# A fused decoder layer: softmax tiles turned by 32x32 block transposes on VectorE and SBUF-to-SBUF transfers

### What is the reference?

```python
c_kv = _lin(hidden_states, W_DKV_w, W_DKV_b)                 # 512 -> 128
k = _lin(c_kv, W_UK_w, W_UK_b).reshape(b, s, H, D)
v = _lin(c_kv, W_UV_w, W_UV_b).reshape(b, s, H, D)
c_q = _lin(hidden_states, W_DQ_w, W_DQ_b)                    # 512 -> 384
q = _lin(c_q, W_UQ_w, W_UQ_b).reshape(b, s, H, D)
scores = jnp.einsum('bqhd,bkhd->bhqk', q, k) * scale
probs = jax.nn.softmax(scores, axis=-1)
attn = jnp.einsum('bhqk,bkhd->bqhd', probs, v).reshape(b, s, H * D)
output = _lin(attn, W_O_w, W_O_b)
...
x = x + _L0_attn_ref(_layernorm(x, axis=-1), ...)
x = x + _L0_xattn_ref(_layernorm(x, axis=-1), ctx_1024, ...)
x = x + _L0_ffn_ref(_layernorm(x, axis=-1), ...)
```

### What was edited?

VectorE transposes the normalized tile in blocks of 32x32 into `blocks` in SBUF (`flip`). When the four tiles of a unit are there, SyncE issues 16 transfers of 32 partitions x 2 KB that carry the blocks to their partitions, into the low half of pT. ScalarE copies it into the high half (128x2048, rounding), and GpSimd subtracts the high half from it in place. The tokens of a query product are taken in another order (in `latent`), so that the columns come out right. ScalarE now normalizes two of the four tiles. The value product works on unit u-2 instead of u-1, the output tiles on u-3, with four output banks and a smaller mixT. The semaphore that counted all of this is split into several; the loading of head weights moves into the same iterations, and the kernel is built with a scratch area of 8192 for dynamic transfers.

```diff
-        pT = sb("pT", [P, 2, 2, QT, S], F32R, mid)
-        mixT = sb("mixT", [P, 2, 2, 2, S], F32R, mid)
+        pT = sb("pT", [P, 2, 2, QT * S], F32R, mid)
+        mixT = sb("mixT", [P, 2, 2, S], F32R, mid)
+        blocks = sb("blocks", [P, 2, QUADS, QT, QT * BLK], F32, mid)
...
-            def lap(pair, another=True):
-
-                sp.wait_ge(att_product, splits["F", 4, 0] + PER_LAP * (pair - 1))
-                load_head(2 * pair + 1)
-
-                with sp.Fori((pair - 1) * FILL, (pair - 1) * FILL + FILL) as i:
+            def iteration(u, lap):
+                if has(u):
+                    sp.wait_ge(flipped, QT * u + QT + lap * (QT * LAP))
+                    hold(sp, v_product, u - 1 + lap * LAP)
+                    for k in range(QUADS):
+                        rows_of = slice(BLK * k, BLK * (k + 1))
+                        for a in range(QUADS):
+                            sp.dma_start(
+                                f32(pT[rows_of, u % 2, 1, a * S:(a + 1) * S]),
+                                blocks[BLK * a:BLK * (a + 1), u % 2, k].rearrange("p c f -> p (c f)"),
+                            ).then_inc(flip_moved[u % 2], 16)
+                if fold_of(u) and fold_of(u) in (("M", 0), ("N", 1)):
+                    h = 2 * (u // LAP + lap + 1) + 1 + (fold_of(u)[0] == "N")
+                    if not isinstance(h, int) or h < H:
+                        sp.wait_ge(f_product, fold_no(u, lap))
+                        load_head(h)
+                if has(u) and u < UNITS - LAP:
+                    i = u + lap * LAP
                     sp.dma_start(sorted_dram[bass.ds(i * P, P), :], zero_rows[:]).then_inc(zeroed, 16)
-                if another:
-                    sp.wait_ge(att_product, splits["F", 6, 0] + PER_LAP * (pair - 1))
-                    load_head(2 * pair + 2)
-
-            with sp.Fori(1, LAPS - 1) as pair:
-                lap(pair)
-            lap(LAPS - 1, another=False)
-
-
-            sp.wait_ge(att_product, splits["Q", UNITS - 1, 0])
+
+            laps(sp, iteration, {}, loops=UNITS // LAP - 3)
...
+                tiles = lap * (QT * LAP)
+
+                def normalize(s):
+                    n = QT * (u + 1) + s
+                    pool.wait_ge(rowinv_ready, n + 1 + tiles)
+                    pool.sem_inc(probs_begun, 1)
+                    pool.tensor_scalar(probs[:, s, :], probs[:, s, :], rowinv[:, n % 8:n % 8 + 1], None,
+                                       ALU.mult).then_inc(probs_pool, 1)
+
+                if has(u + 1):
+                    normalize(0)
+                    normalize(1)
+                if has(u - 1):
+                    part = pT[:, (u - 1) % 2]
+                    pool.wait_ge(flip_high, u + lap * LAP)
+                    pool.tensor_tensor(part[:, 1, :], f32(part[:, 1, :]), f32(part[:, 0, :]),
+                                       ALU.subtract).then_inc(flip_low, 1)
                 for s in range(QT):
-                    if has(u + 1):
-                        n = QT * (u + 1) + s
-                        pool.wait_ge(rowinv_ready, n + 1 + lap * (QT * LAP))
-                        pool.sem_inc(probs_begun, 1)
-                        pool.tensor_scalar(probs[:, s, :], probs[:, s, :], rowinv[:, n % 8:n % 8 + 1], None,
-                                           ALU.mult).then_inc(probs_ready, 1)
-                    if outs_of(u, s) and outs_of(u, s)[0] >= (LAPS - 1) * B and u >= UNITS - LAP:
-
-                        bb, i = outs_of(u, s)
...
+                def exponent(s):
+                    n = QT * (u + 1) + s
+                    act.wait_ge(negmax_ready, n + 1 + tiles)
+                    if n >= QT:
+                        act.wait_ge(flipped, n - QT + 1 + tiles)
+                    act.activation(probs[:, s, :], bank[s % 2][:], ACT.Exp, bias=negmax[:, n % 8:n % 8 + 1],
+                                   accum_out=rowsum[:, n % 8:n % 8 + 1]).then_inc(exp_done, 1)
+
+                def normalize(unit, s):
+                    n = QT * unit + s
+                    act.wait_ge(rowinv_ready, n + 1 + tiles)
+                    copy(probs[:, s, :], probs[:, s, :], rowinv[:, n % 8:n % 8 + 1]).then_inc(probs_act, 1)
+
                 for s in range(QT):
-                    if has(u):
-                        act.wait_ge(att_product, split_no("T", u, s, lap))
-                        copy(pT[:, u % 2, 0, :, s * P:(s + 1) * P],
-                             bank[2 + s % 2][:].rearrange("p (k c) -> p k c", k=QT)).then_inc(att_high, 1)
+                    if s == 0 and has(u - 3):
+                        w = u - 3
+                        act.wait_ge(v_product, w + 1 + lap * LAP)
+                        copy(mixT[:, w % 2, 0, :], bank[5][:]).then_inc(v_high, 1)
                     if has(u + 1):
-                        n = QT * (u + 1) + s
-                        act.wait_ge(negmax_ready, n + 1 + tiles)
-
-                        act.activation(probs[:, s, :], bank[s % 2][:], ACT.Exp, bias=negmax[:, n % 8:n % 8 + 1],
-                                       accum_out=rowsum[:, n % 8:n % 8 + 1]).then_inc(exp_done, 1)
-                    if s == 2 and has(u + 2):
+                        exponent(s)
+                    if s == 0 and has(u):
+                        normalize(u, 3)
+                    if s == 1 and has(u + 2):
                         q = u + 2
-                        act.wait_ge(att_product, split_no("Q", q, 0, lap))
+                        act.wait_ge(q_product, q + 1 + lap * LAP)
                         act.activation(qT[:, q % 2, 0, :], bank[4][:], ACT.Identity,
-                                       bias=qb_now[:, q % 2:q % 2 + 1]).then_inc(att_high, 1)
+                                       bias=qb_now[:, q % 2:q % 2 + 1]).then_inc(q_high, 1)
+                    if s == 2 and has(u - 1):
+                        act.wait_ge(flip_moved[(u - 1) % 2], slot_wait(u - 1, lap, 16 * QUADS * QUADS))
+                        copy(pT[:, (u - 1) % 2, 0, :], f32(pT[:, (u - 1) % 2, 1, :])).then_inc(flip_high, 1)
+                    if s == 3 and has(u + 1):
+                        normalize(u + 1, 2)
                     if s == 3 and fold_of(u):
                         kind, j = fold_of(u)
-                        act.wait_ge(att_product, split_no("F", u, 0, lap))
-                        fold_high_part(kind, j, (u // LAP + lap + 1) % 2, bank[4]).then_inc(att_high, 1)
-                    if s == 3 and has(u - 1):
-                        v = u - 1
-                        act.wait_ge(att_product, split_no("V", v, 0, lap))
-                        copy(mixT[:, v // 2 % 2, v % 2, 0, :], bank[5][:]).then_inc(att_high, 1)
+                        act.wait_ge(f_product, fold_no(u, lap))
+                        fold_high_part(kind, j, (u // LAP + lap + 1) % 2, bank[4]).then_inc(f_high, 1)
...
-                q, v = u + 2, u - 1
+                q, w = u + 2, u - 3
+
+                def flip(n):
+                    unit, s = n // QT, n % QT
+                    if s < 2:
+                        dve.wait_ge(probs_pool, 2 * unit + s + 1 + 2 * LAP * lap)
+                    else:
+                        dve.wait_ge(probs_act, 2 * unit + s - 1 + 2 * LAP * lap)
+                    if unit >= 2 and s == 0:
+                        dve.wait_ge(flip_moved[unit % 2], slot_wait(unit - 2, lap, 16 * QUADS * QUADS))
+                    dve.transpose(blocks[:, unit % 2, :, :, BLK * s:BLK * (s + 1)].rearrange("p b c j -> p c b j"),
+                                  probs[:, s, :]).then_inc(flipped, 1)
+
                 for s in range(QT):
                     n = QT * (u + 1) + s
+                    if s == 0 and has(w):
+                        dve.wait_ge(v_high, w + 1 + lap * LAP)
+                        low(mixT[:, w % 2, 1, :], bank[5][:], mixT[:, w % 2, 0, :]).then_inc(v_split, 1)
                     if has((n - 1) // QT):
                         invert(n - 1, lap)
                     if has(u + 1):
                         dve.wait_ge(scores_ready, n + 1 + tiles)
                         dve.tensor_reduce(negmax[:, n % 8:n % 8 + 1], bank[s % 2][:], AX.X, ALU.max,
                                           negate=True).then_inc(negmax_ready, 1)
-                    if has(u):
-                        dve.wait_ge(att_high, split_no("T", u, s, lap))
-                        low(pT[:, u % 2, 1, :, s * P:(s + 1) * P], bank[2 + s % 2][:].rearrange("p (k c) -> p k c", k=QT),
-                            pT[:, u % 2, 0, :, s * P:(s + 1) * P]).then_inc(att_split, 1)
-                    if s == 2 and has(q):
-                        dve.wait_ge(att_high, split_no("Q", q, 0, lap))
-                        low_bias(qT[:, q % 2, 1, :], bank[4][:], qb_now[:, q % 2:q % 2 + 1], qT[:, q % 2, 0, :]).then_inc(att_split, 1)
+                    if has((n - 2) // QT):
+                        flip(n - 2)
+                    if s == 1 and has(q):
```

(161 more changed lines are left out.)

10 lines of the change are left out of this document (4 added, 6 removed).

### What did one profiled run look like?

One profiled execution on the slowest core, in us unless ns is written; L12 is line 12 of the kernel. 1 busy time (PEld: TensorE's weight loads), 2 busy tenths in 40 slices (PEclk: granted clock), 3 DMA queues, 4 the chain that ended last, 5 costly groups with the idle time before them and its releaser, 6 DMA issues.

```text
span 1565.2 us, 24752 instructions
## 1 busy us (share of the span) xinstructions
PE 1480.8 (95%) x7820; PEld 1254.2 (80%) x7821; DVE 888.5 (57%) x1825; ACT 678.5 (43%) x1426; POOL 605.7 (39%) x449
## 2 busy tenths in 40 slices
PE   5889999999999999999999987898999999999996
PEld 4768888888888878888888875778899888888995
DVE  5646666666666666666666667755533232323554
ACT  3345455554554554545545544433323444434221
POOL 0045454444544544545444661102452222331332
PEclk9999999999999999999999998997999999999998
DMA  4000202001002020010020000012451443342453
GB/s 165 16 1 7 78 1 70 16 0 69 15 2 82 0 69 15 0 69 15 0 69 1 23 26 13 1 56 83 155 196 55 165 142 136 123 179 84 147 161 108
DMA packets 39819, 102.20 MB, mean 65 GB/s; under 512 B 5760, under 2 KB 5760, under 8 KB 38368
## 3 DMA queue, kind: packets, MB, share of 16 engines
q1 hardware_dynamic: 24368, 48.54, 9.2%
q0 software_dynamic: 10080, 42.61, 7.8%
q10 hardware_dynamic: 5328, 10.49, 1.8%
HBM read 56.53 MB, written 36.70 MB: 60 GB/s over the span
## 4 chain that ended last, share of the span: by engine, by line
PE 72%; DMA 7%; DVE 7%; ACT 6%; issue 4%; POOL 1%; ACTq 1%; DVEq 0%; POOLq 0%; SPq 0%
PE bank L268 20%; PE bank L270 19%; PE bank L269 19%; PE bank L1303 6%; DMA picked<-sorted_rows,choice_row 4%; DMA rows<-sorted_rows 3%; DVE qT L901 2%; PE bank L1439 1%; ACT qT L735 1%; PE bank L1231 1%; ACT probs L730 1%; PE bank L1403 1%; PE bank L1224 1%; PE bank L1228 1%; DVE xnT L898 1%
## 5 line engine op out<-in xcount | busy, mean ns | idle before, releaser
L596 POOL TENSOR_SCALAR probs<-probs,rowinv 128x512 f32<-128x512 f32 x256 | 400.7, 1565 | 441.3 <-DVE rowinv L945 439.3
L683 ACT ACTIVATE pT<-bank 128x512 fp32r<-128x512 f32 x272 | 162.4, 598 | 364.1 <-PE bank L1303 354.9
L898 DVE SCALAR_TENSOR_TENSOR pT<-bank,pT 128x512 fp32r<-128x512 f32 x272 | 186.8, 687 | 63.6 <-ACT pT L683 63.5
L956 DVE TENSOR_REDUCE negmax<-bank 128x1 f32<-128x512 f32 x256 | 174.7, 682 | 60.2 <-PE bank L270 60.1
L730 ACT ACTIVATE probs<-bank,negmax 128x512 f32<-128x512 f32 x256 | 175.4, 685 | 36.2 <-DVE negmax L956 36.2
L268 PE MATMUL bank<-ew,xT 128*128 128x352 f32 (+1 forms) x544 | 182.3, 335 | 1.8 <-DVE xT L898 1.5
L270 PE MATMUL bank<-ew,xT 128*128 128x352 f32 (+1 forms) x544 | 176.5, 324 | 0.0
L269 PE MATMUL bank<-ew,xT 128*128 128x352 f32 (+1 forms) x544 | 176.2, 324 | 0.0
L1303 PEld LDWEIGHTS bank<-ident,probs 128*128 128x128 f32 x1024 | 127.6, 140 | 34.3
L1303 PE MATMUL bank<-ident,probs 128*128 128x128 f32 x1024 | 153.5, 272 | 0.0
L983 DVE TENSOR_TENSOR resid<-resid,bank 128x512 f32<-128x512 f32 x128 | 88.0, 688 | 95.3 <-PE bank L270 95.3
(11 more groups left out here) (198 smaller groups left out, 3113.0 us busy)
## 6 DMA issues: line engine op xcount, KB each, us to landing
sorted_rows<-zero_rows SPq DMA_DIRECT2D x56, 256.0 KB, 3.6
ew_raw<-gate_up_w POOLq DMA_DIRECT2D x10, 1408.0 KB, 6.1
pack<-heads_w SPq DMA_DIRECT2D x16, 576.0 KB, 4.1
rows<-sorted_rows SPq DMA_DIRECT2D x36, 256.0 KB
sorted_rows<-y_out ACTq DMA_DIRECT2D x36, 256.0 KB, 2.1
rows<-xn SPq DMA_DIRECT2D x32, 256.0 KB
ew_raw<-down_w POOLq DMA_DIRECT2D x20, 256.0 KB, 6.6
resid<-x SPq DMA_DIRECT2D x4, 1024.0 KB, 10.9
```

Source lines behind the costliest of these rows:

```text
L596: pool.tensor_scalar(probs[:, s, :], probs[:, s, :], rowinv[:, n % 8:n % 8 + 1], None, ALU.mult).then_inc(probs_ready, 1)
L683: return act.activation(dst, src, ACT.Copy, scale=scale)
L898: return dve.scalar_tensor_tensor(dst, src, scale, f32(hi), ALU.mult, ALU.subtract)
L956: dve.tensor_reduce(negmax[:, n % 8:n % 8 + 1], bank[s % 2][:], AX.X, ALU.max, negate=True).then_inc(negmax_ready, 1)
```

### How long did it take before?

| | before |
|---|---|
| device time | 1568.42 us |
| profiled execution's span | 1565.2 us |
| TensorE matmul busy, whole span | 1480.8 us (95%) |
| 400 to 500 us: PE, DVE, ACT, POOL busy | 99.08, 65.76, 51.12, 47.08 us |
| granted clock in that stretch | 1.00 |
| softmax tiles in 300 to 800 us | 153 (pT subtractions on DVE) |
| 900 to 1000 us: PE busy, granted clock | 82.48 us, 0.91 |
| row maximum, one tile (DVE) | 682 ns |
| pT subtraction, one tile (DVE) | 687 ns |
| pT copy from PSUM, one tile (ACT) | 598 ns |
| exponent, one tile (ACT) | 685 ns |

### Did it help?

The edit cost 3.3% of the run time.

The kernel after takes 1619.36 us (median of 4 runs, 1614.7 to 1623.63) against 1567.97 us before: a ratio of 1.0327, 95% interval 1.0298 to 1.0356. It is 3.3% slower, where 5% faster had been forecast. The profiled execution has a span of 1617.5 us.

What follows compares the result with a forecast made beforehand. TensorE was taken to bound the attention stage. 1568 us less 88 gained over 64 units, plus 10 at both ends, gave 1490 us, 8 in 10 between 1455 and 1545.

Steps and rivals of the forecast that it cites:

- TensorE was the limit before, and lost work: In the attention stage TensorE is the limit, busy 99.08 of 100 us; removing four block transposes saves 1.76 us a unit.
- the new work of the other engines fits: In a unit of attention, GpSimd 8.2 us, ScalarE about 7.8 and VectorE about 9.2 must fit into 11.3 us.
- the term of the transfers: Per unit of attention, sixteen transfers at 332 ns of issue, the last landing 2.9 us after its own: 7.9 us.
- the right ring: Around pT in attention: transfers, copy (at most 2.4), subtraction (5.1), products 4.9 us into next iteration: 15.4 us against 16.2.
- the price at which it turns slower: Attention loop over 27 us per two units, from transfers about 0.9 us each or slow transposes: 1605 us; chance slower 0.14.
- the ends: At both ends of the attention, the deeper lag costs about 10 us of thinly filled TensorE.
- the gain in the middle: Over the attention's 64 units, from 13.07 to 11.7 us each: 64 x 1.37 = 88 us gained.
- The clock: In the attention, gaps on TensorE could lower its granted clock too; no size was given.

### Why was the prediction wrong?

**The main cause.** The sixteen transfers of a unit are issued one behind the other on one queue, and each holds it for 0.63 us whatever it carries. They take 10.0 us, 11.5 until the last has landed (15 x 0.63 and 2.0). This sits in a ring that has to come round once in two units: transfers, copy, subtraction, value product, and back to the same half of pT. The numbers that show it: the attention (first to last exponent) took 839.4 us with sixteen transfers, 742.6 us with the same megabyte a unit in eight or in four, and 744.7 us with none at all; with sixteen of half the size it still took 828.4 us. Before the change it took 814.5 us. In whole times: 1619 us with sixteen, 1521 with four. The four and the eight leave every block in its own partitions, and sixteen transfers that do so were not run; but the time on the queue was the same for each transfer in both kinds, 0.61 to 0.63 us. TensorE feels it at a place further on: ScalarE's copy waits for the transfers, the high and low part of mixT stand behind it, and TensorE waited 35.4 us for mixT from 300 to 800 us with sixteen transfers, 3.8 with four. A third buffer for the blocks, or another order of the copy on ScalarE, was not tried, so how much of the loss such a change would save is open.

**Right: TensorE was the limit before, and lost work.** The transposes were taken off the limiting engine, and with fewer transfers the gain is there: 11.7 us a unit had been reckoned from rows of 300 to 800 us. With four transfers 169 tiles pass in these 500 us, which is 11.8 us a unit; over the whole attention it is 742.6 / 63.75 (255 tiles from the first exponent to the last), 11.65 us. With four transfers TensorE is busy 95.8% of the middle of the attention.

**Right: the new work of the other engines fits.** A transposition of 128x512 in blocks takes 702 ns on VectorE, the copy of 128x2048 1.91 us, the subtraction 4.57 us (2.4 and 5.1 had been reckoned at most). With the transfers alone taken out, the engines' new work runs in 744.7 us.

**Wrong: the term of the transfers.** It said 16 issues of 332 ns and a landing, 7.9 us. The 332 ns were read from a store of 256 KB from SBUF to DRAM in the kernel before; a move from SBUF to SBUF took 591 ns on the same queue, plus 0.04 us to the next. The fifteen steps up to the last issue took 9.5 us where 5.0 had been put, and the landing 2.0 where 2.9 had been put (the fastest of that store). The term came to 11.5 us, 3.6 more. The prediction had found the right ring and reckoned 15.4 us used of 16.2 up to the value product. With the measured sizes it is 11.5 + 2.0 + 4.6 = 18.1 us, 1.9 too many, and another 0.9 passes before the product starts. The ring as traced takes 24.7 us for two units (from 514.53 to 539.27, with only the tail of one folding of weights in it), against 21.9, paced by TensorE, in such a stretch with four transfers. The rings that start next take 25.0, 24.8, 26.7 and 27.4 us, the last with a folding in it. The mean over the attention is 2 x 839.4 / 63.75 = 26.3 us, against 23.3 (2 x 11.65) with four transfers. So the ring as traced is 2.9 us too long (24.74 against 21.88), and the mean 3.0. Apart from the transfers it holds 24.7 - 11.5 = 13.2 us, which leaves 21.9 - 13.2 = 8.7 us for them, an estimate. The 7.9 us of the prediction would just have fitted, the 6.7 of eight transfers did, and 11.5 did not: the size of this one term decided the sign.

The trace before had a nearer row, which was not used: in its last part the same queue issues 32 moves of 256 KB from SBUF to SBUF, far apart from each other.

```profile
L548 SPq DMA_DIRECT2D rows<-xn x32: 485/486/539, 1061.7 to 1533.3; - x32
```

With 0.485 us the prediction's own sum is 15 x 0.485 + 2.9 = 10.2 us of transfers, and 10.2 + 2.4 + 5.1 = 17.7 us against the 16.2 that it had. An estimate, but it would have said that the ring does not fit.

**Wrong: the price at which it turns slower.** The prediction asked for 0.9 us a transfer or a ring of 27 us. 0.63 us were enough. A ring of 26.3 us against 25.6 before (2 x 814.5 / 63.75) makes 24.9 us of the 52.3 that the profiled executions differ by; 30.9 us come before and behind the attention, and the experts took 3.5 less.

**A wait that looks like a cause.** In the trace after TensorE waits for the head weights that queue behind the transfers (8.2 us in four waits before its weight loads, 300 to 800 us). With these loads issued from ScalarE the waits were gone and the kernel took 1621.5 us, no less than 1619.4.

**Too small: the ends.** 10 us had been put down for the deeper lag. From the last exponent to the first product of the second attention it took 17.3 us before, 37.5 after, 29.6 with no transfers. So about 12 us of the 20.2 come without any transfer, with the lag and its longer path (transpose, copy, subtraction), and about 8 with the transfers. Another 6.8 us pass between there and the first expert; with four transfers it is 6.5, so the transfers are not the reason. The order of the last iterations may be, but that was not tried. The 3.9 us at the start appear in some variants and not in others (0.8 with no transfers, 0.1 with half the bytes) and are not explained.

**Too large: the gain in the middle.** 13.07 us a unit was read from 300 to 800 us, but 814.5 / 63.75 = 12.78 is the mean over the attention before. Against 11.65 that is 72 us, not 88. Together with the ends this explains why the kernel with four transfers stands at 1521 us and not at 1490: 16 us less in the middle, 12 more at the ends (22.1 instead of 10), and 2.8 in the experts, which have one tile of 6.9 us more.

**The clock.** The prediction said that gaps on TensorE could lower its granted clock, and put no price on it. From 300 to 400 us the granted clock was 0.92 with TensorE busy 86.7 us of 100, against 1.00 at 99.1 before; from 600 to 700 it was 1.00 at 87.8. So the lower clock came with gaps, but not with all of them. Over 300 to 800 us it was 0.97, and 1.00 with four transfers. An estimate of its price: 3% of the 440 us that TensorE was busy there is 13 us in 500, so about 22 us of the attention's 839.4 if all of it lay on the path. It is not needed to explain why the ring is too long: from 514 to 541 us products start 0.23 us apart, as before, and the ring takes 24.7 us all the same.

### What carries over to other kernels?

Price a transfer by its issue on the queue as well as by its bytes, and take the price from a transfer of the same kind (a store to DRAM said 332 ns, a move from SBUF to SBUF in the same trace 486, and the new moves took 591): here sixteen small ones held the queue for 10.0 us a unit, four with the same bytes for 2.4. Then add up the ring of each buffer that is written by a transfer: how long from one writing to the next, against the time that the limiting engine needs for as many units. Where it goes over, an engine that has just been relieved stands idle; below it, the transfers cost nothing that was measured here (742.6 us with four or eight, 744.7 with none). Then look at what stands behind the waiting instruction on its engine: here TensorE waited for mixT, which is made from a unit whose transfers had long landed.

The Trainium skill, "DMA: Bandwidth & Descriptors", Rules for kernel authors, advises one 128-partition transfer in place of two to disjoint partition halves. The runs agree for the queue: one move over 128 partitions held it for 0.61 us, and each of two over 64 for 0.62, though the attention took 742.6 us either way. But that form does not make this rearrangement: it carried the blocks to other places than the attention needs, and a form in few transfers that puts them right was not tried. So the 1521 us with four transfers are the time of a kernel that leaves the right order out, not a gain that can be had.

### What did the runs show of the hardware?

- A move from SBUF to SBUF issued by SyncE held its queue for about 0.6 us whether it carried 32, 64, 128 or 256 KB (16 in 10.03 us, 16 in 10.03 us, 8 in 4.96 us, 4 in 2.42 us), while the stores to DRAM of 256 KB on the same queue took 332 ns in the kernel before and 411 (median) in the kernel after, each behind a unit's moves. A single move from SBUF to SBUF of 256 KB took 486 ns there in the kernel before. What makes the differences was not tried.
- From the start of the issue to the landing it took 2.0 us at 64 KB, 2.5 us at 256 KB (medians).
- VectorE's block transpose of 128x512 in float32 from SBUF to SBUF took 702 ns, with the output in scattered runs of 32 elements; a maximum over 128x512 took 678.
- Nothing shows that the moves slowed the other engines: with 121 GB/s of DMA (four transfers) TensorE was busy 478.91 us of 500, with 30 GB/s (none) 478.90, and ScalarE 311.73 and 312.12.
